# Values set aside, x loaded in halves, and weighted values in one piece of 512 columns

### Which function is being tuned?

```python
xn = layernorm(x)                                   # x: [1, 2048, 128]
x = x + attn(xn) + ffn(xn)

# attn: 16 heads of 8, 4 key/value heads, each shared by 4 query heads
x1 = xn + global_latent_attn(rmsnorm(xn, norm1_w))  # causal; k and v from x @ w_kv_down @ w_k_up (w_v_up)
attn = x1 + local_gqa_attn(rmsnorm(x1, norm2_w))    # causal with a window of 32
# in both: q and k are rotated (rope), then normalised per head;
# softmax(q k^T / sqrt(8)) v, the heads merged, times wo

# ffn: fp4_linear quantises both operands to FP4 in blocks of 16 and multiplies the dequantised values
ffn = fp4_linear(silu(fp4_linear(xn, w_gate)) * fp4_linear(xn, w_up), w_down)   # 352 inner features
```

### What was edited?

The copies of the values leave the work item `proj` and become an item `vals` of its own; for the first global chunk and the last local chunk these items form chains of their own with a rank of their own. The load of the first chunk of x is split into two halves on two queues, and the weight loads get three semaphores in place of one. The transposes of the queries wait for the query steps of `rope` alone. `PV_COLS` goes from 256 to 512. The planner gets a second set of ranks for the time when all scores are ordered, a limit on slow help by ScalarE (`HELP_SLOW`), and help by ScalarE with the last local chunk in the tail; all its constants have new values. What is computed stays the same.

```diff
-JOB_BANK, JOB_SLACK = 6, 1.77
+JOB_BANK, JOB_SLACK = 6, 1.75
-PV_COLS = 256
+PV_COLS = 512
...
-PATIENCE = {"start": 3.14, "middle": 0.11, "tail": 0.29}
-RANK = {"turns": 1.67, "between": 1.11, "post": 2.49, "final": 3, "local": 2.15, "local_last": 1.05,
-        "keys_soon": 0.49, "keys": 1.84, "ffn_late": 1.94, "ffn": 2.47, "downs_held": 1.12, "downs": 2.64,
-        "qk": 0.64, "qk_early": 2.66, "pv": 3, "pv_single": 2.98, "pv_lag": 2.6}
-SAME_MODE, SCORES_AHEAD, PV_HOLD = 1.35, 2.81, 8
-PE_LATE = 0.24
-HELP_LATE, HELP_BUSY = -0.42, 0.6
+VALUES_ASIDE = (("global", 0), ("local", NC - 1))
+PATIENCE = {"start": 2.32, "middle": 0.01, "tail": 0.15}
+RANK = {"weights": 0.1, "vals": 0.93, "turns": 0.33, "between": 1.98, "post": 3, "final": 3, "local": 2.98,
+        "local_last": 0.79, "keys_soon": 0.1, "keys": 1.28, "ffn_late": 2.14, "ffn": 3, "downs_held": 0.25,
+        "downs": 2.98, "qk": 0.52, "qk_early": 1.93, "pv": 0.1, "pv_single": 0.1, "pv_lag": 3}
+RANK_TAIL = {"vals": 2.25, "turns": 1.63, "between": 0.4, "post": 3, "final": 0.1, "local": 2.31, "local_last": 1.77,
+             "ffn_late": 3, "ffn": 1.92, "downs_held": 0.82, "downs": 2.54, "qk": 2.37, "qk_early": 2.9, "pv": 0.64,
+             "pv_single": 1.87, "pv_lag": 0.31}
+HELP_SLOW = 2.12
+SAME_MODE, SCORES_AHEAD, PV_HOLD = 1.92, 0, 10
+PE_LATE = 0.3
+HELP_LATE, HELP_BUSY = 0.3, 1.13
...
-FFN_FROM, FFN_TO = 81.3, 202.93
-BLOCK_PACE, KEYS_LEAD = 1.51, 77.12
-X_LOADED = (4.8, 5.6, 6.3, 7.0)
-WEIGHTS_LOADED, FFN_LOADED = 7.0, 9.0
+FFN_FROM, FFN_TO = 73.8, 131.66
+BLOCK_PACE, KEYS_LEAD = 1.78, 25.62
+X_LOADED, HALF_LOADED = (4.4, 5.6, 6.3, 7.0), 4.6
+LATENT_LOADED, WEIGHTS_LOADED, FFN_LOADED = 5.0, {"w_q": 5.9, "w_local": 7.2}, 9.0
...
-    items = [("norm", k, c), ("turn_x", k, c)] + [("proj", k, c, i) for i in range(n_proj(c))]
-    if k == "local":
-        items.append(("projv", c))
+    halves = range(n_proj(c))
+    items = [("norm", k, c), ("turn_x", k, c)]
+    if (k, c) in VALUES_ASIDE:
+        items += [("proj", k, c, i) for i in halves]
+    else:
+        items += [x for i in halves for x in (("proj", k, c, i), ("vals", k, c, i))]
+        if k == "local":
+            items.append(("projv", c))
...
-    keys[1:1] = [("w_turn",), ("w_q",), ("w_up",)]
+    weights = [("w_turn",), ("w_q",), ("w_up",)]
...
-            t = max(t, self.seen("DVE", ("rope", k, c)))
+            t = max(t, self.op_done.get((("rope", k, c), Q_TWICE), 1e9))
...
+        if not self.coming["global"] and self.next_block == RG * len(self.quads):
+            self.rank = RANK_TAIL
...
+        if self.rank is RANK_TAIL and self.help_step(t, 1e9, True):
+            return True
...
-            if self.reader.get(item, "ACT") == "ACT" and len(step) > 2 and self.step_ready(item, op, "ACT") <= t and t + step[2] <= wanted + HELP_LATE:
+            if self.reader.get(item, "ACT") == "ACT" and len(step) > 2 and self.step_ready(item, op, "ACT") <= t and t + step[2] <= wanted + HELP_LATE \
+                    and t + step[2] <= max(t, self.free["DVE"]) + step[0] + HELP_SLOW:
...
-            sp.dma_start(x_sb[:, chunk(0), :], x_v[:, chunk(0), :]).then_inc(x_loaded[0], 16)
-            sp.dma_start(kvd_raw[:], g_kv_down).then_inc(attn_w_loaded, 16)
-            sp.dma_start(kvup[:, 0:KC], g_k_up).then_inc(attn_w_loaded, 16)
-            sp.dma_start(kvup[:, KC:2 * KC], g_v_up).then_inc(attn_w_loaded, 16)
-            sp.dma_start(wq_raw["global"][:], g_wq).then_inc(attn_w_loaded, 16)
-            sp.dma_start(nw["global"][:], norm1_w.rearrange("(d a) -> d a", a=1)).then_inc(attn_w_loaded, 16)
+            sp.dma_start(x_sb[:, 0:SIZES[0] // 2, :], x_v[:, 0:SIZES[0] // 2, :]).then_inc(x_loaded[0], 16)
+            sp.dma_start(kvd_raw[:], g_kv_down).then_inc(latent_w_loaded, 16)
+            sp.dma_start(kvup[:, 0:KC], g_k_up).then_inc(latent_w_loaded, 16)
+            sp.dma_start(kvup[:, KC:2 * KC], g_v_up).then_inc(latent_w_loaded, 16)
+            sp.dma_start(wq_raw["global"][:], g_wq).then_inc(query_w_loaded, 16)
+            sp.dma_start(nw["global"][:], norm1_w.rearrange("(d a) -> d a", a=1)).then_inc(query_w_loaded, 16)
...
+            act.dma_start(x_sb[:, SIZES[0] // 2:SIZES[0], :], x_v[:, SIZES[0] // 2:SIZES[0], :]).then_inc(half_loaded, 16)
...
-                    pe.wait_ge(attn_w_loaded, 16 * 11)
+                    pe.wait_ge(latent_w_loaded, 16 * 3)
...
-                    dve.wait_ge(attn_w_loaded, 16 * 11)
+                    dve.wait_ge(query_w_loaded, 16 * 2)
```

More of the change, by code:

```diff
@@ L202, in make_chains @@
     roots = {k: [("root", k, c) for c in range(NC)] for k in ("global", "local")}
-    return {"key_roots": roots["global"], "value_roots": roots["local"], "turns": [], "between": between, "post": post, "local": local, "keys": keys, "ffn": ffn, "downs": downs, "final": final}
+    aside = {f"values_{k}": [("vals", k, c, i) for i in range(n_proj(c))] + [("projv", c)] * (k == "local")
+             for k, c in VALUES_ASIDE}
+    return {**aside, "weights": weights, "key_roots": roots["global"], "value_roots": roots["local"], "turns": [], "between": between, "post": post, "local": local, "keys": keys, "ffn": ffn, "downs": downs, "final": final}
 RSQRT, QUANT_END = 9, 9
@@ L302, in steps @@
         n = min(2, SIZES[c] - 2 * half)
-        return [(one(n * (QC + KC)), (), act(n * (QC + KC)))] + [(0.19, (), act(32) + 0.09)] * n
+        return [(one(n * (QC + KC)), (), act(n * (QC + KC)))]
+    if kind == "vals":
+        return [(0.19, (), act(32) + 0.09)] * min(2, SIZES[item[2]] - 2 * item[3])
     if kind == "projv":
@@ L347, in __init__ @@
         self.tanh_queue = []
+        self.rank = RANK
         self.last_mode = None
@@ L395, in pe_ready @@
         if kind == "w_turn":
-            return WEIGHTS_LOADED
+            return LATENT_LOADED
         if kind == "w_up":
@@ L406, in pe_ready @@
             c = item[1]
-            t = max(self.seen("DVE", ("proj", "local", c, i)) for i in range(n_proj(c)))
+            t = max(self.seen("DVE", ("vals", "local", c, i)) for i in range(n_proj(c)))
             if c >= LOCAL_BUFS and self.quads_done <= self.last_quad.get(("local", c - LOCAL_BUFS, GROUP_PAIRS - 1), 1e9):
@@ L436, in step_ready @@
         if kind == "norm" and item[1] == "global":
-            t = X_LOADED[min(item[2], len(X_LOADED) - 1)]
+            t = HALF_LOADED if item[2] == 0 and op == SIZES[0] // 2 else X_LOADED[min(item[2], len(X_LOADED) - 1)]
         elif kind == "norm":
@@ L460, in step_ready @@
         elif kind in ("w_q", "w_local"):
-            t = WEIGHTS_LOADED
+            t = WEIGHTS_LOADED[kind]
         elif kind == "quant_w":
@@ L470, in step_ready @@
                 t = max(t, self.seen("DVE", ("rope", item[1], item[2] - 1)))
-            if op:
-                t = max(t, self.seen("DVE", ("root",) + item[1:3]))
+        elif kind == "vals":
+            t = max(self.seen("DVE", ("proj",) + item[1:]), self.seen("DVE", ("root",) + item[1:3]))
         elif kind == "root":
@@ L481, in free_bank @@
         free = [b for b in range(BANKS) if self.bank_free[b] <= t]
-        waiting = self.next_block < RG * len(self.quads) and self.scores_left(t) < JOB_SLACK
+        waiting = self.rank is RANK and self.next_block < RG * len(self.quads) and self.scores_left(t) < JOB_SLACK
         if JOB_BANK in free or waiting or not free:
@@ L535, in pe_step @@
         if self.next_block < RG * len(self.quads) and self.score_banks(t):
-            rank = RANK["qk" if self.scores_left(t) < SCORES_AHEAD else "qk_early"]
+            rank = self.rank["qk" if self.scores_left(t) < SCORES_AHEAD else "qk_early"]
             found.append((rank - SAME_MODE * (self.last_mode == "qk"), 0.0, "qk", None))
@@ L544, in pe_step @@
                 ready = self.exp_end[u["n"]]
+                if q.kind == "global":
+                    ready = max([ready] + [self.seen("DVE", ("vals", "global", chunk_of(p.v), (p.v - FIRST[chunk_of(p.v)]) // 2))
+                                           for p in q.pieces[0]])
+                else:
+                    ready = max(ready, self.seen("DVE", ("projv", q.c)))
                 if q.first and q.group:
@@ L549, in pe_step @@
                 single = lag < PV_HOLD and not self.part and self.next_block < RG * len(self.quads)
-                rank = RANK["pv_lag" if lag > 0.6 * RING else "pv_single" if single else "pv"]
+                rank = self.rank["pv_lag" if lag > 0.6 * RING else "pv_single" if single else "pv"]
                 found.append((rank - SAME_MODE * (self.last_mode == "pv"), ready, "pv", None))
@@ L589, in pe_step @@
                 self.bank_user[b], self.bank_free[b] = item, 1e9
+                if item[0] == "proj":
+                    self.bank_user[b] = ("vals",) + item[1:]
             d = pe_parts(item)[part] + (MODE_SWITCH["full"] if self.last_mode != "full" else 0)
@@ L642, in pressing @@
         if name in ("turns", "between", "post", "final"):
-            return RANK[name]
```

(60 more changed lines are left out.)

### What does the profiler show before the change?

The page is one execution under the profiler, slowest core; times in us unless marked ns, Lnnn a source line. Parts: engine busy times, 40 slices in busy tenths (PEclk is TensorE's granted clock), DMA queues, the critical chain, the costliest instruction groups (busy, mean ns, idle before and its releaser), DMA issues.

```text
span 340.7 us, 10763 instructions
## 1 busy us (share of the span) xinstructions
PE 326.1 (96%) x4515; PEld 166.4 (49%) x4515; DVE 272.6 (80%) x733; ACT 296.1 (87%) x353; POOL 9.8 (3%) x34
## 2 busy tenths in 40 slices
PE   7999998999989999989999999999999999999975
PEld 2544554545535543445444445443445545477554
DVE  2899999999999976798986359626659959399995
ACT  1269989999999999999999999999999999975260
POOL 7300000000000000000000000000000000000000
PEclk9999999999999999999999999999999999999999
DMA  7200000000000000000000000000000100000002
GB/s 193 63 3 2 2 3 3 2 2 2 2 3 3 2 2 0 4 3 2 3 2 0 2 2 2 2 4 2 2 0 2 35 1 2 2 5 0 2 25 72
DMA packets 6677, 3.90 MB, mean 11 GB/s; under 512 B 1062, under 2 KB 6502, under 8 KB 6630
## 3 DMA queue, kind: packets, MB, share of 16 engines
q1 hardware_dynamic: 5766, 2.73, 2.9%
q10 hardware_dynamic: 864, 0.49, 0.5%
HBM read 2.17 MB, written 1.05 MB: 9 GB/s over the span
## 4 chain that ended last, share of the span: by engine, by line
PE 53%; DVE 27%; ACT 12%; issue 6%; POOL 0%; ACTq 0%; DVEq 0%; POOLq 0%
PE o_acc L1257 25%; ACT probs L1167 11%; PE scores L1217 8%; PE scores L1393 6%; PE scores L1412 2%; DVE o_sb L1617 2%; PE scores L1283 2%; PE scores L1323 2%; DVE QT_global L1680 1%; PE scores L1367 1%; DVE qs L1459 1%; DVE q_tmp L1467 1%; PE scores L1401 1%; PE scores L1353 1%; DVE att_local L1629 1%
## 5 line engine op out<-in xcount | busy, mean ns | idle before, releaser
L1167 ACT ACTIVATE probs<-scores 128x1024 f32<-128x1024 f32 (+1 forms) x297 | 270.7, 1049 | 7.3 <-PE scores L1222 4.6
L1257 PE MATMUL o_acc<-probs,Vg 128*32 128x256 f32 (+1 forms) x2304 | 144.0, 373 | 2.8 <-ACT probs L1167 1.5
L1257 PEld LDWEIGHTS o_acc<-probs,Vg 128*32 128x32 f32 x2304 | 60.6, 109 | 59.9 <-issue 23.3
L1217 PE MATMUL scores<-QT_global,KT_g 32*128 32x512 f16 (+3 forms) x640 | 53.7, 351 | 1.1 <-ACT probs L1167 0.3
L1217 PEld LDWEIGHTS scores<-QT_global,KT_g 32*128 32x128 f16 x640 | 14.2, 91 | 50.2 <-ACT probs L1167 38.6
L1283 PE MATMUL scores<-ident 128*128 128x512 f16 x133 | 33.5, 401 | 3.3 <-POOL ident L1061 1.9
L1752 DVE SCALAR_TENSOR_TENSOR h<-t_gate,scores 128x352 f32<-128x352 f32 x16 | 8.2, 513 | 27.3 <-ACT t_gate L1177 27.3
L1393 PE MATMUL scores<-wguT,xqT 128*128 128x352 f32 x64 | 26.7, 507 | 0.2
L1283 PEld LDWEIGHTS scores<-ident 128*128 128x128 f16 x133 | 12.9, 102 | 18.9 <-issue 3.9
L1757 DVE SCALAR_TENSOR_TENSOR h<-h,scores 128x352 f32<-128x352 f32 x16 | 8.3, 520 | 10.2 <-PE scores L1393 9.7
L1393 PEld LDWEIGHTS scores<-wguT,xqT 128*128 128x128 f32 x64 | 9.7, 188 | 7.1 <-issue 3.2
(11 more groups left out here) (195 smaller groups left out, 395.8 us busy)
## 6 DMA issues: line engine op xcount, KB each, us to landing
x_sb<-in_L_attn_hidden SPq DMA_DIRECT2D x4, 256.0 KB, 4.2
out<-x_sb SPq DMA_DIRECT2D x4, 256.0 KB, 2.3
rope_sb<-rope_tables ACTq DMA_DIRECT2D x1, 256.0 KB, 3.8
hq<-in_L_ffn_w_gate SPq DMA_DIRECT2D x1, 176.0 KB
hq<-in_L_ffn_w_up SPq DMA_DIRECT2D x1, 176.0 KB
wd_raw<-in_L_ffn_w_down SPq DMA_DIRECT2D x1, 176.0 KB, 4.9
l_wq_raw<-in_L_attn_l_wq ACTq DMA_DIRECT2D x1, 64.0 KB, 3.6
g_wq_raw<-in_L_attn_g_wq SPq DMA_DIRECT2D x1, 64.0 KB, 3.2
```

The costliest lines, as they stand in the source:

```text
L1167: nc.scalar.activation(probs[:, slot:slot + nb, 0:wide], scores[:, u["bank"]:u["bank"] + nb, 0:wide], ACT.Exp, scale=EXP_SCALE).then_inc(e ...
L1217: mm = nc.tensor.matmul(scores[:, banks[i], p.col:p.col + p.hi - p.lo], KT["global"][rows[i], p.g, 0, p.k0:p.k0 + P], qt[:, p.lo:p.hi], st ...
L1257: mm = nc.tensor.matmul(o_acc[RQ * i:RQ * (i + 1), lo:hi], v, probs[:, (RG * n + i) % RING, at:at + hi - lo], start=q.first and part == 0 ...
```

### What were the times without the change?

| | before |
|---|---|
| time, median of 3 runs | 341.67 us (341.46 to 342.3) |
| time of the profiled execution | 342.57 us |
| its span in the profile | 340.7 us |
| granted TensorE clock | 1.00 |
| TensorE matmuls (PE) busy | 326.1 us, 96%, 4515 instructions |
| TensorE weight loads (PEld) busy | 166.4 us, 49% |
| ScalarE (ACT) busy | 296.1 us, 87%, 353 instructions |
| VectorE (DVE) busy | 272.6 us, 80%, 733 instructions |
| chain that ended last | PE 53%, DVE 27%, ACT 12%, issue 6% |

### Did it help?

The kernel now needs 0.87% more time.

The changed kernel takes 345.13 us (median of 4 runs, 344.27 to 345.67) against 341.77 us (median of 4 runs, 341.46 to 342.3) for the kernel before: 1.0087 times as long, 95% interval 1.0069 to 1.0105. It is slower by a little under 1%, and the forecast was faster. The profiled executions took 344.27 and 342.57 us, with spans of 342.4 and 340.7 us, so their traces show 1.7 us of a difference of 3.4 us.

A forecast was written before the change was run, and what follows sets the result against it. The prediction took ScalarE's exponentials to set the pace between fill and tail, with VectorE the limit in the tail. It summed 341.7 - 3.5 (start) - 3.5 (tail) = 334.7 us, 8 times in 10 between 328.5 and 340.5.

The forecast's parts named there:

- One piece of 512 moves the same columns as two of 256 and can save only overhead; I count nothing for it.: Weighted values on TensorE: joining two pieces of 256 columns into one of 512 was counted as no gain or loss.
- ScalarE sets the pace in the middle, and TensorE has a little slack.: Between fill and tail: ScalarE, busy 39.76 of 40.00 us from 160 to 200 us, sets the pace; TensorE has slack.
- The price of waiting.: Scores behind a 1.0 us piece wait 0.5 us longer; ScalarE starved 24 times loses 12 us, giving 347 us; slower 0.10.
- The start, forecast as 3.5 us.: Before the first exponential: earlier transposes of x, values set aside and earlier query transposes move it from 24.43 to about 20.9 us.
- the latent weights' matmul waited for all eleven weight loads: At the start: this wait held back the transposes of x; separate semaphores would start them near 6.9 us, gaining 2.7 us.
- the 0.4 us for the values set aside: At the start: setting the values aside takes 0.4 us out of VectorE's way before the rotation.
- the 0.5 us for earlier query transposes: At the start: query transposes, released by the widened keys at 21.94 us, may start once queries are done, 0.5 us earlier.
- The end moves with the first exponential, as ScalarE is saturated behind it.: From the first exponential to the end: the 3.5 us gained at the start shorten the whole time by 3.5 us.
- The tail, forecast as 3.5 us shorter.: VectorE-limited tail of 41 us: own ranks, ScalarE's help and earlier feed-forward end save some 3.5 us; least certain term.

### Why was the prediction wrong?

The prediction was 334.7 us, 7 us faster; measured were 345.13 us against 341.77 us, 1.0087 times as long (1.0069 to 1.0105). The main cause of the outcome is the middle of the kernel, between the first exponential and the last one of the global attention. It grew by 6.4 us (270.07 to 276.48 us in the traces), more than the 4.7 us that start and tail gained. On TensorE 5.5 us of that are idle time: its waits for exponentials went from 2.2 to 8.8 us while its work stayed within 0.9 us. On ScalarE 4.3 us are more work, copies and the like mostly taken over from VectorE, and 2.1 us idle time. Joining the two pieces of weighted values alone, in the kernel before and in its old order, gives the same picture on TensorE: 5.8 us more in the middle, idle time up from 6.2 to 11.8 us at 264 us of work, and 348.44 us in all, 1.0182 times before (1.0144 to 1.0221). So the coarse piece by itself is shown to be enough for a loss of this size. How much of the loss in the change is the piece and how much ScalarE's added work stays open: with 256 columns put back into the changed kernel and the order planned anew, TensorE's waits for exponentials fell by 3.7 of the 6.6 us and the middle by 3.8 us, but TensorE had 2.65 us less work in it, mostly feed-forward work moved into a longer tail, its idle time fell by only 1.1 us, and the whole kernel took 351.56 us.

- **"One piece of 512 moves the same columns as two of 256 and can save only overhead; I count nothing for it."** This is the main step that failed: a term put at nothing. As work the size is indeed almost neutral: the weighted values' matmuls are busy 142.3 us in place of 144.0. As a unit of order it is not: joining the pieces alone cost 6.0 us (348.44 us against 342.41). Between two quads of scores there is room for about two exponentials, 1.94 us. Scores, two feed-forward matmuls and a whole piece took 2.12 us, so ScalarE waited 0.16 to 0.18 us; in a period with scores and one piece alone TensorE had nothing short to go on with and waited 0.44 us in turn. Two pieces of half the size can be dealt out over such periods: in the kernel before, 61 of the 144 quads have other work between their two pieces.
- **Larger matmuls.** The Trainium skill's page "Perfetto Trace Analysis", section "Optimizing Tensor Performance", says that larger matmuls are more efficient than smaller ones where possible. The trace agrees by 1.7 us of busy time; with the pieces joined alone the middle nevertheless grew by 5.8 us, through the order around them.
- **ScalarE sets the pace in the middle, and TensorE has a little slack.** The slack that this premise gave TensorE was not there to be relied on: from 160 to 200 us TensorE was busy 39.89 of 40 us before, more than ScalarE's 39.76. Adding 4.1 us of work to TensorE in the changed kernel, by cutting 45 pieces again and putting the halves behind the next scores, made the middle 4.2 us longer (349.33 us in all). Giving four operations of ScalarE back to VectorE lowered ScalarE's busy time in the middle by 1.1 us and left the time at 346.22 us, no faster than the change. Over the middle of the kernel before both engines are near their limit, 264 and 266 of 270 us, and each starts the other: what counts is how well their turns fit. If ScalarE did set the pace, its added work, 4.3 us in the middle, should have been a term of the sum; the forecast had none for it.
- **The price of waiting.** The prediction did name late scores behind the longer piece as the strongest way to end slower, at 347 us. It had the mechanism, but gave a chance of 0.10 to slower. It reckoned with 24 waits of 0.5 us, 12 us in all; the exponentials waited for the global scores 17 times, 2.9 us in all, against 1.1 us before, so that its 347 us lie near the measured time is partly luck.
- **The start, forecast as 3.5 us.** The transposes of x start at 6.93 us, where 6.9 was forecast, and 2.5 us arrive at the first exponential. The reason given, that the latent weights' matmul waited for all eleven weight loads, is not what the trace shows: right up to it, without an idle gap, TensorE ran 20 filler matmuls that the planner puts in until it takes the weights to be there, and 11 in the changed kernel. So that 6.9 came out is partly luck. Of the 2.7 us gained at the transposes of x 2.5 are left at the first exponential, so neither the 0.4 us for the values set aside nor the 0.5 us for earlier query transposes arrived there. The latter start 3.0 us earlier, at 18.92 us, but the scores wait for the keys too, whose transposes ScalarE copies from 20.08 us on.
- **The end moves with the first exponential, as ScalarE is saturated behind it.** This step of the prediction failed also by itself. With the new start, 256 columns and the old constants for all that follows, the first exponential was 1.6 us earlier and the kernel took 344.85 us, 1.0075 times before (1.0052 to 1.0098). The planner made another order, and this one has a middle 2.6 us longer at the same work of TensorE and a tail 1.2 us longer. Whether the earlier times alone change the order so, or also the items for values and the earlier query transposes that this run kept in later chunks, and which decision of the planner costs the time, was not tried.
- **The tail, forecast as 3.5 us shorter.** It is 2.2 us shorter, 44.0 us in place of 46.2, counted from the end of the last exponential of the global attention: the right sign, two thirds of the size.
- **The constants.** All constants of the planner changed with the rest. With 512 columns alone, the old constants and the order planned anew, the kernel took 355.69 us in a single execution, some 10 us more than the change. So the rest of the change, its constants, start and tail together, is worth that much beside the larger piece; the run does not say which part of it.

### What carries over to other kernels?

When two engines feed each other through a few buffers and both are over 95% busy, ask of a larger work unit how it fits between two turns of the other engine, and not only what overhead it saves. An engine's busy share does not tell which of two such engines sets the pace, and a longer stretch should be split into work and idle time on both: here it was idle time on TensorE and mostly added work on ScalarE. A run that adds or removes work on one of them alone tells more. And where a list scheduler makes the order, any change of a size or of a start time makes a new order, so test a part once with the order held still and once planned anew before a gain is carried over from one end of the kernel to the other.

### What was not expected of the hardware?

Two pieces of 256 columns and one of 512 cost TensorE almost the same when they stand back to back: 16 matmuls of the small size took 1.0 us before, 8 of the large one 1.06 us in the timeline above, of which the last 0.06 us overlap with what follows (278.45 to 279.45). As an estimate from the run with 45 pieces cut again, an extra piece with other work between costs about 0.09 us (4.1 us for 45).

The same 11 filler matmuls at the start also took different times in two executions. In the changed kernel they took 3.98 us, and in the run with four of ScalarE's operations given back to VectorE, whose start is planned alike, 4.79 us:

```profile
1.88 4.79 PE L1341 MATMUL scores<-ident 128*128 128x512 f16 x11 [1.88 <-POOL ident L1118]
```

They followed each other every 0.43 us up to 4.8 us in the first and up to 6.1 us in the second, and faster from there. The granted clock reads 1.00 in both stretches, so why they sped up earlier in one is not shown. The first matmul on the latent weights followed at 5.68 and 6.50 us, and the first exponential moved with it from 21.89 to 22.61 us. The run with the new start and the old constants had the slower fillers too, 4.88 us, so some 0.9 us of the 2.5 us gained at the start were missing there for this reason.
